# State-space layer and mixture of experts in one kernel: who weighs the up product, and new orders on three engines

**Profiler page.** How to read it: one execution, slowest core, us unless ns; L and a number is a source line. 1 busy time by engine, 2 the same in 40 slices (tenths; PEclk the granted TensorE clock), 3 DMA queues, 4 the chain that set the end, 5 groups by cost and what they waited for, 6 DMA issues and landing times. The chain is left out here.

```text
span 199.0 us, 2790 instructions
## 1 busy us (share of the span) xinstructions
PE 187.0 (94%) x874; PEld 147.2 (74%) x874; DVE 180.2 (91%) x265; ACT 96.5 (49%) x155; POOL 158.2 (80%) x113
## 2 busy tenths in 40 slices
PE   7689989799999999999999999999799999998983
PEld 2337767576877888787878888888588888886772
DVE  1889999999999979998999999999699999999952
ACT  2499865763446953443435446444243434433110
POOL 1145899999587969999989898996998989996200
PEclk9999999999999999999999999999999999999999
DMA  5924945658763798999794949599838394823033
GB/s 179 344 76 162 392 162 147 170 143 182 192 121 105 128 297 219 297 319 244 192 255 151 250 142 242 154 253 254 165 92 214 112 212 111 201 44 71 3 105 105
DMA packets 17480, 35.86 MB, mean 180 GB/s; under 512 B 2105, under 2 KB 4474, under 8 KB 17466
## 3 DMA queue, kind: packets, MB, share of 16 engines
q1 hardware_dynamic: 14202, 25.73, 40.3%
q0 software_dynamic: 2720, 9.44, 25.4%
q10 hardware_dynamic: 544, 0.52, 0.8%
HBM read 24.80 MB, written 1.18 MB: 131 GB/s over the span
## 5 line engine op out<-in xcount | busy, mean ns | idle before, releaser
L683 DVE TENSOR_TENSOR_SCAN ps<-ps,bx 128x512 f32<-128x512 f32 x64 | 78.2, 1222 | 2.5 <-POOL bx L351 2.5
L351 POOL TENSOR_TENSOR bx<-u,bb 128x1024 f32<-128x1024 f32 x31 | 78.8, 2542 | 0.0
L516 ACT ACTIVATE ps<-delta,A 128x512 f32<-128x512 f32 x64 | 44.3, 692 | 69.0 <-DVE hc L692 67.7
L871 PE MATMUL ps<-w_r,hid 128*128 128x256 f32 (+1 forms) x272 | 64.8, 381 | 3.0 <-POOL hid L365 2.3
L871 PEld LDWEIGHTS ps<-w_r,hid 128*128 128x128 f32 (+1 forms) x272 | 50.9, 189 | 13.6 <-issue 6.0
L827 PE MATMUL ps<-xh,wg_h 128*128 128x512 f32 x132 | 56.7, 429 | 2.1 <-DVE ag L712 0.9
L365 POOL TENSOR_TENSOR hid<-ag,qs 128x512 f32<-128x512 f32 (+1 forms) x33 | 47.7, 1444 | 12.4 <-DVE ag L712 12.0
L827 PE MATMUL ps<-xl,wg_h 128*128 128x512 f32 x132 | 52.1, 395 | 0.0
L827 PE MATMUL ps<-xh,wg_l 128*128 128x512 f32 x132 | 52.1, 395 | 0.0
L692 DVE TENSOR_TENSOR hc<-ps,cc 128x512 f32<-128x512 f32 x64 | 44.2, 691 | 2.4 <-PE ps L879 0.2
L827 PEld LDWEIGHTS ps<-xh,wg_h 128*128 128x128 f32 x132 | 24.8, 188 | 9.7 <-issue 5.0
(11 more groups left out here) (75 smaller groups left out, 85.0 us busy)
## 6 DMA issues: line engine op xcount, KB each, us to landing
bb<-rows SPq DMA_DIRECT2D x32, 256.0 KB, 4.5
cc<-rows SPq DMA_DIRECT2D x32, 256.0 KB, 4.2
hc<-hc POOLq DMA_DIRECT2D x15, 512.0 KB, 5.8
w_r<-w SPq DMA_DIRECT2D x17, 384.0 KB, 5.8
hc<-soft POOLq DMA_DIRECT2D x2, 512.0 KB, 6.8
out<-xt SPq DMA_DIRECT2D x3, 256.0 KB, 2.2
xt<-x SPq DMA_DIRECT2D x1, 512.0 KB, 4.8
delta<-soft POOLq DMA_DIRECT2D x1, 512.0 KB, 6.2
```

What stands on the lines that cost most here:

```text
L351: pool.tensor_tensor(bx[:, s % 2, :, :], u[:, :, tokens(b)], bs[:, None, :].to_broadcast([P, KC, L]), ALU.mult).then_inc(bx_ready, KC)
L516: act.activation(ps[:, DA + kc, :], delta[:, kc, tokens(b)], ACT.Exp, scale=A[:, kc * N + n:kc * N + n + 1]).then_inc(dA_ready, 1)
L683: dve.tensor_tensor_scan(ps[:, DA + kc, :], ps[:, DA + kc, :], bx[:, s % 2, kc, :], 0.0, ALU.mult, ALU.add).then_inc(scanned, 1)
L871: last = pe.matmul(acc(b)[:, j, :], units(hid, k)[:, j * P:(j + 1) * P], w_r[0:rows_used, m % WS, 2 * KC * P:], start=first and j % 2 == 0 ...
```

**Starting point.**

| | us |
|---|---|
| median of three runs | 201.38 |
| the profiled execution, its own time | 201.49 |
| span of its trace | 199.0 |
| TensorE (PE) busy | 187.0 (94%) |
| VectorE (DVE) busy | 180.2 (91%) |
| GpSimd (POOL) busy | 158.2 (80%) |
| ScalarE (ACT) busy | 96.5 (49%) |
| scans, DVE L683, x64 | 78.2 |
| scan inputs bx, POOL L351, x31 | 78.8 |
| tanh, ACT L526, x34 | 20.0 |
| idle of ACT ahead of the decays L516, released by DVE's hc | 67.7 |

**Reference program.**

```python
xn = layernorm(x)
# state-space layer, 256 channels, 16 states
dt, Bmat, Cmat = split(xn @ W_xproj.T)                # 64, 16, 16
delta = softplus(dt @ W_dt.T + b_dt)
h[t] = exp(delta[t] * A) * h[t-1] + delta[t] * Bmat[t] * xn[t]
y[t] = sum_n h[t, :, n] * Cmat[t, n] + D * xn[t]
# experts: 8 of width 176, the best 2 by softmax of xn @ Wr; one shared of width 704
moe = sum_e C[:, e] * ((silu(xn @ Wg[e]) * (xn @ Wu[e])) @ Wd[e])
shared = sigmoid(xn @ Wsg) * ((silu(xn @ Sg) * (xn @ Su)) @ Sd)
out = x + y + moe + shared
```

**Change tried.** Six steps, k = 13, 16, 19, 22, 25 and 28, are in a list COPIED. In these ScalarE copies the up product from its PSUM bank to qs, and GpSimd multiplies qs in place by the weights; VectorE's multiplication is left out there. VectorE does both scans and then both products with C. ScalarE does the tanh ahead of both decays, and the conversion of later weights behind them. On GpSimd the pair addition that follows a skip addition is issued one step later (at k - 3 in SKIP), and the addition to delta and the product u one step later each; the softplus logarithm moves by one step too.

```diff
--- before.py
+++ after.py
@@ -63,6 +63,14 @@
 
 def last_k(m):
     return max(k for k, (c, b) in enumerate(FFN) if c == m)
+
+
+
+COPIED = [k for k in range(13, S - 2, 3)]
+
+
+def weighed_by(k):
+    return sum(i not in COPIED for i in range(k + 1))
 
 
 def gated_by(k):
@@ -184,6 +192,8 @@
         th_ready = sem("th_ready")
         ag_ready = sem("ag_ready")
         q_ready = sem("q_ready")
+        u_copied = sem("u_copied")
+        q_pool = sem("q_pool")
         hid_ready = sem("hid_ready")
         hid_last = sem("hid_last")
         down_done = sem("down_done")
@@ -357,9 +367,17 @@
                     pool.wait_ge(u_ready, kc + 1)
                     pool.tensor_tensor(bx[:, 0, kc, :], u[half(0, kc)], bb[:, 0, :], ALU.mult).then_inc(bx_ready, 1)
 
+            def weigh_copied(k):
+                pool.wait_ge(u_copied, COPIED.index(k) + 1)
+                qk = units(qs, k)
+                pool.tensor_tensor(qk, qk, cb[:, FFN[k][1], :], ALU.mult).then_inc(q_pool, 1)
+
             def hidden(k):
                 pool.wait_ge(ag_ready, k + 1)
-                pool.wait_ge(q_ready, k + 1)
+                if k in COPIED:
+                    pool.wait_ge(q_pool, COPIED.index(k) + 1)
+                else:
+                    pool.wait_ge(q_ready, weighed_by(k))
                 if k >= 2:
                     pool.wait_ge(down_done, k - 1)
                 pool.tensor_tensor(units(hid, k), units(ag, k), units(qs, k), ALU.mult).then_inc(hid_ready, 1)
@@ -402,17 +420,21 @@
                     replicate(1)
                 if k < S:
                     drive(k)
+                if k - 3 in SKIP:
+                    add_pair((k - 3) // 2)
                 for m in range(3, CHUNKS):
                     if (m == k + 2 if m < WS else k == first_k(m) - 2):
                         low_w(m)
-                if k == 9:
+                if k == 10:
                     add_delta()
-                if k == 11:
+                if k == 12:
                     make_u()
                 if k - 1 in SKIP:
                     add_skip(SKIP.index(k - 1))
-                if k % 2 == 0 and k // 2 <= PAIRS:
+                if k % 2 == 0 and k // 2 <= PAIRS and k - 2 not in SKIP:
                     add_pair(k // 2 - 1)
+                if k in COPIED:
+                    weigh_copied(k)
                 hidden(k)
 
         @block.scalar
@@ -515,6 +537,11 @@
                     act.wait_ge(hc_ready, KC * (s - 1) + kc + 1)
                 act.activation(ps[:, DA + kc, :], delta[:, kc, tokens(b)], ACT.Exp,
                                scale=A[:, kc * N + n:kc * N + n + 1]).then_inc(dA_ready, 1)
+
+            def copy_up(k):
+                act.wait_ge(u_done, k + 1)
+                act.wait_ge(hid_ready, k - 1)
+                act.activation(units(qs, k), up_rows(k), ACT.Copy).then_inc(u_copied, 1)
 
             def tanh(k):
                 if whole(k):
@@ -554,27 +581,27 @@
             high_w(3)
             normalise(TB, TB + 2)
             for k in range(1, NF):
+                if k in COPIED:
+                    copy_up(k)
+                tanh(k)
+                if k == 1:
+                    normalise(TB + 2, NT)
                 if k < S:
                     decay(k, 0)
                 if k == 7:
                     gates(1)
+                    take_z(0)
+                if k < S:
+                    decay(k, 1)
                 for m in range(WS, CHUNKS):
                     if first_k(m) - 2 == k:
                         high_w(m)
-                tanh(k)
-                if k == 1:
-                    normalise(TB + 2, NT)
-                if k == 4:
-                    turned_x(1)
-                if k == 7:
-                    take_z(0)
-                if k < S:
-                    decay(k, 1)
                 if k < 4:
                     high_w(k + 3)
                 if k + 1 in SKIP:
                     skip(SKIP.index(k + 1))
                 if k == 4:
+                    turned_x(1)
                     high_x(1)
                 if k == 5:
                     copy_proj()
@@ -584,6 +611,7 @@
                     take_z(1)
                 if k == 8:
                     soft_exp_both()
+                if k == 9:
                     soft_log_both()
                     act.preload_act_table_set("exp_and_others")
             act.wait_ge(y_final, 2 * NB)
@@ -714,7 +742,7 @@
 
             def hidden_last(k):
                 dve.wait_ge(ag_ready, k + 1)
-                dve.wait_ge(q_ready, k + 1)
+                dve.wait_ge(q_ready, weighed_by(k))
                 dve.wait_ge(down_done, k - 1)
                 dve.tensor_tensor(units(hid, k), units(ag, k), units(qs, k), ALU.mult).then_inc(hid_last, 1)
 
@@ -757,12 +785,15 @@
                 if s < S:
                     for kc in range(KC):
                         scan(s, kc)
+                    for kc in range(KC):
                         weigh_h(s, kc)
-                        if k == 5:
+                    if k == 5:
+                        for kc in range(KC):
                             low_x(1, kc)
                 else:
                     finish(0)
-                weigh_up(k)
+                if k not in COPIED:
+                    weigh_up(k)
                 silu(k)
                 if k == 6:
                     logits(1)
@@ -837,7 +868,9 @@
                 elif k == 4:
                     pe.wait_ge(q_ready, 3)
                 elif k > 4:
-                    pe.wait_ge(q_ready, k)
+                    pe.wait_ge(q_ready, weighed_by(k - 1))
+                    if k - 1 in COPIED:
+                        pe.wait_ge(u_copied, COPIED.index(k - 1) + 1)
                     if not whole(k - 1):
                         pe.wait_ge(ag_ready, k)
                 project(m, b, banks(k)[1], 1 if whole(k) else 0).then_inc(u_done, 1)
```

**After the run.** Run time went up by 5.9%.

The changed kernel takes 213.41 us, the median of four runs (212.43 to 214.69), against 201.51 us (201.22 to 201.93) for the kernel before: the ratio is 1.0593, with a 95% interval of 1.0531 to 1.0654. It is 11.9 us slower. The profiled execution took 212.43 us, with a span of 210.5.

What follows compares the result with a forecast made beforehand. The prediction took TensorE to set the pace, with VectorE and GpSimd nearly full: 201.4 - 1.2 (pair addition) - 0.8 (other stalls) + 0.8 (GpSimd overfull) = 200.2 us, range 198.4 to 202.4.

Steps and rivals of the forecast that it cites:

- The step that failed: ScalarE, tanh ahead of the decays: it has room for six copies, and the new order costs nothing with gate products in time.
- What bounds the kernel: From 100 to 130 us TensorE, busy all 30.00 us, sets the pace; VectorE has 29.55 and GpSimd 28.18.
- GpSimd overfilled: Steps 13 to 28: six more products on GpSimd, 8.7 us, up to about 2.5 too much; 0.8 us lost after its lead.
- The rival that I named: GpSimd sets the pace, TensorE waits 0.5 us in six copied steps, old stalls partly remain: 202.8 us; chance of slower 0.25.
- The pair addition behind the skip addition: GpSimd stood 1.81 us until 138.74 for the skip transfer; issuing the pair one step later removes TensorE's 1.18 us wait.

**Why the prediction was wrong.**

A step k below is the time from the down product of step k - 1 to that of step k on TensorE; the kernel has 34. Each weight chunk is split into a high part, which ScalarE makes, and a low part, which GpSimd makes from it.

**The main cause.** The kernel became slower because ScalarE's new order puts the conversion of the next weights (the high part) behind the tanh and both decays of the step. With that conversion alone put back ahead of the tanh, the changed kernel took 204.8 us in place of 213.4; and ScalarE's new order alone, in the kernel before, made 209.8 us of 201.7. The second cause is the six weighings on GpSimd: without the copies the changed kernel took 208.4 us, 5.0 less.

**The step that failed** is the sentence that ScalarE's new order "costs nothing where gate products come in time". That step counted ScalarE's free time, the tanh and the decays, and left out who waits for the third thing that moved with them. The diff shows it: `high_w` went from ahead of the tanh to behind `decay(k, 1)`. Its reader is GpSimd's low part, and GpSimd works in order, with the hidden product behind the low part. Thus a product for a step in the future was put into the chain gate product, tanh, decay, decay, high part, low part, hidden product, down product. In step 16 that chain is 6.26 us from the tanh on without the weighing (only ScalarE's order changed) and 7.40 with it (the whole change), while TensorE's own work lasts 5.2 us. GpSimd's wait for high parts rose from 9.5 to 18.0 us over the kernel. Without copies, the late high parts added 0.76 us to each of steps 14, 16, 18, 20, 26 and 28.

**What bounds the kernel** was read rightly: TensorE with no slack, and VectorE and GpSimd close behind. From step 14 to 28, where no chain was too long and no transfer late, a step took about TensorE's own 4.52 or 5.40 us in every kernel. It follows from the same reading that there is little slack for a longer chain either, and this I didn't carry through.

**GpSimd overfilled** was the right mechanism at the wrong size. I charged six weighings 8.7 us of GpSimd, and GpSimd's busy time rose by 7.7. The sum had 0.8 us for them, since idle time and a lead would swallow the rest; they cost 4.9 us (199.9 us without, 204.8 with them, both with the high parts in time). GpSimd's idle time ahead of a hidden product in the kernel before lay in odd steps (0.80 us in step 15, 0.50 in 17, 0.53 in 19, 0.82 in 25), while three of the six weighings fall in even steps, which have a low part to make and, but for step 22, a pair addition to issue as well. With the high parts in time and the copies in, step 16 took 6.10 us and step 22 6.12 in place of 5.40; an average over six steps doesn't show that. The largest piece was of another kind: GpSimd issued a pair addition 2.7 us later than without copies, TensorE waited 1.95 us for it at step 24 and then ran at half its clock for a while, and that step took 9.17 us in place of 6.07. The clock's part of it, about 1.5 us, is in two of that kernel's four runs. The rival that I named, TensorE waiting 0.5 us in each copied step, was of the first kind, and its 202.8 us was too low also for this cause by itself: 204.8 us. The trade is poor in itself: a product of 680 ns on VectorE becomes one of 1.3 to 1.58 us on GpSimd, 1.52 in the mean. The Trainium skill, "GPSIMD Engine Reference", section 3.1, has a two-input addition 1.96 times slower on GpSimd than on VectorE at 2048 float32 elements. The trace has 2.2 times for the weighing at 512 elements, where VectorE reads one input from PSUM and GpSimd both from SBUF.

**The pair addition behind the skip addition** did what was forecast where I looked, and lost part of it two steps on. In the kernel before, GpSimd issued that pair at 138.74 us, after standing 1.81 us. I had argued that it waited for the skip transfer and not for VectorE, and the traces bear it out: the transfer landed at 138.2 us, and in two other kernels that kept this order the issue also came 0.5 us behind the landing. With the issue one step later and no copies, step 22 took 5.40 us in place of 6.74. But TensorE needs that pair in step 24, and with its issue later still, by the late low part ahead of it, it waited 1.71 us there in the changed kernel (7.34 us for the step in place of 5.41). Step 22 itself gained nothing there, 6.70 us, by the late high part and the weighing. With the high parts in time, what is lost at step 24 is 0.66 us, so the net gain of that move is 0.7 us, against 1.2 in my sum.

**The delta addition**, one step later, was in the diff and not in my sum. It was issued 0.8 us ahead of a pair addition, which landed 12.7 us after its issue; TensorE stood 2.37 us for it at step 12. With that move alone undone (logarithm, delta addition and the product u one step earlier again) the kernel took 210.4 us, 3.0 less than the changed one.

**The other orders** (tanh ahead of the decays, both scans ahead of both products, the moved transfers) together made the kernel faster, 199.9 against 201.7 us, with neither copies nor late high parts. In its trace TensorE still stands 2.4 us for the pair behind the delta addition; the steps that gain are 22 (1.3 us) and 31 (1.0). My forecast of 200.2 us, with a range of 198.4 to 202.4, happens to fit the change without its two costly parts. That is in part luck, since that stall was not in the sum, and neither was the gain at step 31. Which of these orders brings the gain was not tried.

**What to carry to other kernels.**

When an order changes on an engine with time to spare, follow each moved instruction to its reader and on through that reader's program order: an engine that works in program order turns a wait for something needed two steps later into a delay of what is needed now. Write the chain with its durations and compare it with the time that the bounding engine has for it; here, from the tanh to the down product, 6.3 or 7.4 us stood against 5.2. And judge load moved to another engine by the fullest step it falls in, not by its average over a stretch.

**What the runs showed of the hardware.**

**The clock after a stall.** In three of the profiled runs TensorE's clock fell to its lower level after a stall in mid-kernel. In the kernel before with only the copies added, the stretches show this (the first number behind the length is TensorE's busy time, the third last the granted clock):

```profile
139.00:141.00 2.00, 2.00 (x11) 1.56 (x9) 1.97 (x3) 0.69 (x1) 0.53 (x2) 1.00 0.83 267
141.00:143.00 2.00, 0.38 (x2) 0.00 (x0) 1.97 (x4) 1.29 (x3) 1.87 (x3) 1.00 0.59 121
143.00:145.00 2.00, 0.69 (x2) 0.64 (x3) 0.33 (x1) 0.00 (x0) 2.00 (x2) 0.73 1.02 166
145.00:147.00 2.00, 2.00 (x6) 1.55 (x5) 0.08 (x1) 0.00 (x0) 2.00 (x2) 0.50 0.33 123
147.00:149.00 2.00, 2.00 (x9) 1.66 (x8) 1.97 (x3) 0.09 (x1) 2.00 (x2) 0.91 0.53 124
149.00:151.00 2.00, 2.00 (x10) 1.68 (x9) 1.97 (x3) 1.56 (x3) 1.81 (x2) 1.00 0.03 11
```

TensorE was busy 1.07 of 4 us; then the granted clock was 0.50, which is 1.2 in place of 2.4 GHz, and 6 matmuls were done in 2 us where 9 to 11 are usual. So a stall of 2.93 us at step 22 cost another 1.5 us in step 23 (6.09 in place of 4.60). The Trainium skill, "TensorE: Matmul & The Clock Gate", Part 1, says that a monitor of TensorE's activity halves its clock after idleness; the rows agree, 0.73 and 0.91 being stretches that hold both levels. In the changed kernel with only the high parts put back ahead of the tanh it doesn't come in every run: two runs with a mean clock of 0.987 took 205.74 and 205.55 us, two with 0.995 and 0.997 took 204.08 and 204.07. So the same kernel took about 1.5 us more or not, along with the clock.

The length of the stall alone doesn't tell whether the clock falls. It fell after stalls of 2.93, 1.95 and 2.00 us (the last in the changed kernel with only the delta addition moved back). It stayed at 1.00 after stalls of 2.37 and 2.03 us in the changed kernel, and after one of 2.43 us in the kernel with neither copies nor late high parts.

**One transfer behind another.** Two adding transfers of 512 KB issued 0.8 us apart from GpSimd: the second landed after 12.7 us, where 5.7 is the median. In the three other kernels with these two issues as close it took 11.1 to 12.8 us. With 6.1 us between the issues it took 8.7, and in the kernel before, with 6.8 between, 9.3: the distance shortens the transfer, but doesn't bring it to the median, and what else holds it up is open.
